# Two attention layers on eight cores: the short tail of the keys as whole fp32 tiles of 32 rows by 64 columns

### What is the reference?

```python
q = left @ Wq; k = right @ Wk; v = right @ Wv          # first attention, one head, 154 keys, 256 wide
y = softmax(q @ k.T / 16) @ v + left                   # (4, 1024, 256)
Qh, Kh, Vh = heads(y @ W_Q), heads(ctx @ W_K), heads(ctx @ W_V)   # second attention: 16 heads of 64, 154 keys
attn = softmax(Qh @ Kh.T / 8 + causal)
out = y + concat(attn @ Vh) @ W_O
result = layernorm(out) * gamma + beta
```

### What was edited?

The values' tail and the probabilities' tail are no longer cut in parts: each is copied whole, in one copy by ScalarE. For each of four heads there is one fp32 matmul on the 32 rows of its tail keys and its 64 columns. Both pairs of a group are attended in one call, the tails first and then the four main matmuls, and each pair has its own bank. The orders of the engines are changed to fit: `attend 0` (of the group) now comes after `scores 7 1`, and `attend 1` after `scores 11 1`, each followed at once by the next `scores`. The order in which ScalarE takes its other items stays, so `attend_hi 0` stays ahead of `exp 7 0`, and `attend_hi 2` ahead of `exp 11 0`.

```diff
@@ -50,40 +50,39 @@
         queries 1, scores 0 0, queries 2, scores 0 1, keep, scores 1 0, queries 3, scores 1 1, scores 2 0,
         values 0, scores 2 1, values 1, scores 3 0, turn 0, scores 3 1, turn 1, scores 4 0, scores 4 1,
         turn 2, queries 4, scores 5 0, turn 3, scores 5 1, queries 5, scores 6 0, turn 4, scores 6 1,
-        attend 0, scores 7 0, scores 7 1, attend 1, scores 8 0, turn 5, scores 8 1, queries 6, scores 9 0,
-        turn 6, scores 9 1, project 0 1, turn 7, scores 10 0, queries 7, project 1 0, scores 10 1, attend 2,
-        turn 8, scores 11 0, scores 11 1, attend 3, scores 12 0, turn 9, scores 12 1, project 2 0, turn 10,
+        scores 7 0, scores 7 1, attend 0, scores 8 0, turn 5, scores 8 1, queries 6, scores 9 0, turn 6,
+        scores 9 1, project 0 1, turn 7, scores 10 0, queries 7, project 1 0, scores 10 1, turn 8,
+        scores 11 0, scores 11 1, attend 1, scores 12 0, turn 9, scores 12 1, project 2 0, turn 10,
         scores 13 0, project 0 0, scores 13 1, project 2 1, turn 11, scores 14 0, project 1 1, scores 14 1,
-        project 3 1, turn 12, scores 15 0, attend 4, turn 13, attend 5, scores 15 1, project 3 0,
-        project 4 0, attend_half 6 0, turn 14, project 5 0, attend_half 7 0, turn 15, project 6 0,
-        project 7 0, project 5 1, attend_half 6 1, attend_half 7 1, project 4 1, project 6 1, project 7 1""",
+        project 3 1, turn 12, scores 15 0, turn 13, attend 2, scores 15 1, project 3 0, project 4 0,
+        turn 14, project 5 0, attend_half 0, turn 15, project 6 0, project 7 0, project 5 1, attend_half 1,
+        project 4 1, project 6 1, project 7 1""",
     "scalar": """
-        keys0_out, ctx_hi, wq_hi 0, values0_hi, exp0 0, exp0 1, exp0 2, exp0 3, keys_hi 0, wv_hi 0, turn0_hi,
-        keys_hi 1, keys_hi 2, wv_hi 1, wv_hi 2, y_hi 0, y_hi 1, wo_hi 0, wq_hi 1, wo_hi 1, keys_hi 3,
...
         queries_hi 5, exp 6 0, exp 6 1, attend_hi 0, wo_hi 2, exp 7 0, exp 7 1, attend_hi 1, turned_out 5,
+        exp 8 0, exp 8 1, queries_hi 6, turned_out 6, exp 9 0, exp 9 1, tail_out 1, exp 10 0, queries_hi 7,
         exp 10 1, attend_hi 2, turned_out 8, exp 11 0, exp 11 1, attend_hi 3, turned_out 9, exp 12 0,
...
@@ -97,9 +96,14 @@
 
     users, jobs = {name: [] for name in BANKS}, 0
     for kind, *at in ORDERS["tensor"]:
-        if kind in ("queries", "attend", "attend_half"):
+        if kind == "queries":
             users[f"job{jobs % 2}"].append((kind, *at))
             jobs += 1
+        elif kind in ("attend", "attend_half"):
+            for pair in range(2):
+                users[f"job{jobs % 2}"].append((kind, 2 * at[0] + pair) if kind == "attend" else
+                                               (kind, PAIRS - 2 + pair, *at))
+                jobs += 1
         elif kind == "scores":
             users[f"scores{at[1]}"].append((kind, *at))
         elif kind == "turn":
...
@@ -175,8 +179,7 @@
         keys = split("keys", [P, PAIRS, 2 * J])
         v_main = sb("v_main", [P, H * DK])
 
-        v_tail_hi2 = [sb(f"v_tail_hi{pair}", [P, G, PAIR], F32R) for pair in range(2)]
-        v_tail_rest = [sb(f"v_tail_rest{pair}", [P, G, PAIR], F32R) for pair in range(2)]
+        v_tail = sb("v_tail", [P, G, DK])
         qT = split("qT", [P, 4, N])
         exps = sb("exps", [P, RING, HG, J])
         probs = sb("probs", [P, RING, HG * JZ])
...
@@ -185,7 +188,7 @@
         wk_s, wv_s = (pt_main[:, n, :, :].rearrange("p h n -> p (h n)").rearrange("p (k n) -> p k n", k=KD)
                       for n in range(2))
 
-        pt_tail = [sb(f"pt_tail{pair}", [P, N], F32R) for pair in range(2)]
+        pt_tail = sb("pt_tail", [P, N])
         ctx_s = split("ctx", [P, KD, JM])
         cT = split("cT", [P, PAIRS, N])
 
...
@@ -471,19 +470,8 @@
 
             def values_tail_taken():
                 act.wait_ge(v_tail_ready, 1)
-                act.wait_ge(v_tail_blank, 4)
-                src = bank_of("values_tail")[:, 0:D].rearrange("p (g d) -> p g d", g=G)
-                for q in range(HG):
-                    r, o = slice(q * TR, (q + 1) * TR), (q % 2) * DK
-                    last = copy(v_tail_hi2[q // 2][r, :, o:o + DK], src[r, :, :])
-                last.then_inc(v_tail_hi, 1)
-
-            def repeat_values_tail():
-
-                act.wait_ge(v_tail_hi, 1)
-                for pair in range(2):
-                    copy(v_tail_hi2[pair][pair_rows(1 - pair)], v_tail_hi2[pair][pair_rows(pair)])\
-                        .then_inc(v_tail_twice, 1)
+                copy(v_tail[:, :, :], bank_of("values_tail")[:, 0:D].rearrange("p (g d) -> p g d", g=G))\
+                    .then_inc(v_tail_out, 1)
 
             def queries_taken(p):
                 act.wait_ge(queries_ready, p + 1)
...
@@ -525,9 +513,7 @@
                 if g >= 1:
 
                     act.wait_ge(attend_ready, 2 * g)
-                for pair in range(2):
-                    r = pair_rows(pair)
-                    copy(pt_tail[pair][r, cols], bank_of(*user)[r, cols]).then_inc(tail_hi, 1)
+                copy(pt_tail[:, cols], bank_of(*user)[:, cols]).then_inc(tail_out_done, 1)
 
             def attend_half_out(p, half):
                 act.wait_ge(attend_ready, PAIRS - 2 + 2 * half + p % 2 + 1)
...
@@ -639,14 +623,6 @@
                                                     ALU.mult, ALU.subtract)
                 last.then_inc(keys_lo, 1)
 
-            def values_tail_taken():
-                dve.wait_ge(v_tail_hi, 1)
-                src = bank_of("values_tail")[:, 0:D].rearrange("p (g d) -> p g d", g=G)
-                for q in range(HG):
-                    r, o = slice(q * TR, (q + 1) * TR), (q % 2) * DK
-                    last = lo(v_tail_rest[q // 2][r, :, o:o + DK], src[r, :, :], v_tail_hi2[q // 2][r, :, o:o + DK])
-                last.then_inc(v_tail_lo, 1)
-
             def queries_taken(p):
                 dve.wait_ge(q_hi, p + 1)
                 lo(qT[1][:, p % 4, :], bank_of("queries", p)[:, :], qT[0][:, p % 4, :]).then_inc(q_lo, 1)
...
@@ -684,13 +660,6 @@
                     dve.wait_ge(attend_ready, 2 * (g - 1))
                 dve.tensor_copy(pt_main[:, g % 2, :, t * P:(t + 1) * P],
                      bank_of("turn", s)[:, :].rearrange("p (h n) -> p h n", h=HG)).then_inc(main_out, 1)
-
-            def tail_out(user, g, cols=slice(0, N)):
-                for pair in range(2):
-                    r = pair_rows(pair)
-                    dve.wait_ge(tail_hi, 2 * (g + cols.start // (N // 2)) + pair + 1)
-                    lo(pt_tail[pair][pair_rows(1 - pair), cols], bank_of(*user)[r, cols], pt_tail[pair][r, cols])\
-                        .then_inc(tail_lo, 1)
 
             def attend_half_out(p, half):
                 dve.wait_ge(c_hi, PAIRS - 2 + 2 * half + p % 2 + 1)
...
@@ -942,30 +905,29 @@
                 pe.transpose(bank_of(*tail)[:, t * P:(t + 1) * P], probs[:, s % RING, HG * JM:], ident[:, :])\
                   .then_inc(tail_turned, 1)
 
-            def attend_tail(dst, g, pair, cols):
-
-                pe.matmul(dst, v_tail_hi2[pair][:, g, :], pt_tail[pair][:, cols], start=True, stop=False,
-                          skip_group_check=True)
-                pe.matmul(dst, v_tail_rest[pair][:, g, :], pt_tail[pair][:, cols], start=False, stop=False,
-                          skip_group_check=True)
-
-            def attend(p):
-                g, pair = divmod(p, 2)
-                if pair == 0:
-                    pe.wait_ge(main_out, NT * (g + 1))
-                pe.wait_ge(tail_lo, 2 * g + pair + 1)
-                if p == 0:
+            def attend_group(rows, g, cols):
+
+                for h in range(HG):
+                    r, a = slice(h * TR, (h + 1) * TR), h % 2
+                    pe.matmul(rows[h // 2][a * DK:(a + 1) * DK, 0:cols.stop - cols.start], v_tail[r, g, :],
+                              pt_tail[r, cols], start=True, stop=False, skip_group_check=True)
+                for h in range(HG):
+                    a = h % 2
+                    last = pe.matmul(rows[h // 2][a * DK:(a + 1) * DK, 0:cols.stop - cols.start],
+                                     v_main[:, (HG * g + h) * DK:(HG * g + h + 1) * DK],
+                                     pt_main[:, g % 2, h, cols], start=False, stop=True, skip_group_check=True)
+                    if a == 1:
+                        last.then_inc(attend_ready, 1)
+
+            def attend(g):
+                pe.wait_ge(main_out, NT * (g + 1))
+                pe.wait_ge(tail_out_done, g + 1)
+                if g == 0:
                     pe.wait_ge(values_out, 2)
-                    pe.wait_ge(v_tail_lo, 1)
-                    pe.wait_ge(v_tail_twice, 2)
-                free_bank("attend", p)
-                rows = bank_of("attend", p)
-                attend_tail(rows[:, :], g, pair, slice(0, N))
-                for a in range(2):
-                    h = 2 * pair + a
```

(79 more changed lines are left out.)

### Where does the old version spend its time?

How to read it: one execution, slowest core, us unless ns; L and a number is a source line. 1 busy time by engine, 2 the same in 40 slices (tenths; PEclk the granted TensorE clock), 3 DMA queues, 4 the chain that set the end, 5 groups by cost and what they waited for, 6 DMA issues and landing times.

```text
span 99.4 us, 1643 instructions; the slowest of 8 cores (96.3 to 99.4 us)
## 1 busy us (share of the span) xinstructions
PE 86.2 (87%) x526; PEld 67.7 (68%) x526; DVE 59.8 (60%) x143; ACT 66.2 (67%) x213; POOL 48.1 (48%) x62
## 2 busy tenths in 40 slices
PE   5972999498769999999989999999999999999800
PEld 5952959195547977878965589855999649795800
DVE  1000013698956869659794978766777718358581
ACT  5020004899796998989899989967999788371100
POOL 5999000066950145968613994684055582503030
PEclk9999589999999999999999999999999999999998
DMA  1989899995100000000000000000000000000113
GB/s 26 225 133 337 162 242 364 385 309 187 53 0 0 3 3 0 0 0 7 0 0 0 0 0 0 0 7 3 0 3 0 0 0 0 7 0 0 49 56 106
DMA packets 5064, 6.63 MB, mean 67 GB/s; under 512 B 320, under 2 KB 3264, under 8 KB 5056
## 3 DMA queue, kind: packets, MB, share of 16 engines
q1 hardware_dynamic: 5056, 6.53, 22.9%
HBM read 6.00 MB, written 0.52 MB: 66 GB/s over the span
## 4 chain that ended last, share of the span: by engine, by line
PE 61%; DMA 13%; ACT 10%; issue 5%; DVE 4%; SPq 3%; POOLq 1%; DVEq 0%; POOL 0%
PE scores L789 14%; DMA wq_raw<-wq_dram 13%; PE acc L789 12%; PE job L789 9%; PE turned_main L936 8%; PE job L966 6%; PE job L996 2%; PE job L947 2%; PE job L949 2%; ACT pt_tail L406 2%; DVE keys_lo L637 2%; PE turned_main L789 2%; ACT keys_hi L406 2%; ACT v_tail_hi L406 1%; ACT exps L503 1%
## 5 line engine op out<-in xcount | busy, mean ns | idle before, releaser
L354 POOL TENSOR_TENSOR probs<-exps,inv_sums 128x512 f32<-128x512 f32 (+1 forms) x32 | 21.7, 702 | 20.9 <-DVE inv_sums L670 20.8
L503 ACT ACTIVATE exps<-scores,neg_max 128x154 f32<-128x154 f32 x64 | 24.2, 390 | 2.9 <-DVE neg_max L664 1.7
L664 DVE TENSOR_REDUCE neg_max<-scores 128x2 f32<-128x308 f32 x32 | 15.1, 476 | 6.8 <-PE scores L789 6.2
L360 POOL TENSOR_TENSOR cT_lo<-pt_main,cT_hi 128x512 fp32r<-128x512 f32 x4 | 5.1, 1277 | 16.6 <-ACT cT_hi L406 16.6
L503 ACT ACTIVATION_READ_ACCUMULATOR exps<-scores,neg_max 128x1 f32 x64 | 13.0, 204 | 0.0
L789 PE MATMUL scores<-keys_hi,qT_hi 128*128 128x308 f32 x32 | 11.6, 363 | 0.8 <-ACT exps L503 0.6
L789 PEld LDWEIGHTS scores<-keys_hi,qT_hi 128*128 128x128 f32 x32 | 6.1, 190 | 6.1 <-issue 3.4
L936 PE MATMUL turned_main<-ident,probs 128*128 128x128 f32 x64 | 9.8, 276 | 0.2 <-ACT pt_main L406 0.2
L789 PE MATMUL scores<-keys_lo,qT_hi 128*128 128x308 f32 x32 | 9.7, 304 | 0.0
L789 PE MATMUL scores<-keys_hi,qT_lo 128*128 128x308 f32 x32 | 9.7, 303 | 0.0
L936 PEld LDWEIGHTS turned_main<-ident,probs 128*128 128x128 f32 x64 | 7.4, 140 | 2.8 <-issue 2.0
(11 more groups left out here) (136 smaller groups left out, 214.2 us busy)
## 6 DMA issues: line engine op xcount, KB each, us to landing
pt_main<-wk_dram SPq DMA_DIRECT2D x2, 512.0 KB, 11.0
wq_raw<-wq_dram SPq DMA_DIRECT2D x2, 512.0 KB, 13.4
pt_main<-wv_dram SPq DMA_DIRECT2D x2, 512.0 KB, 12.4
wo_raw<-wo_dram SPq DMA_DIRECT2D x2, 512.0 KB, 13.5
x_cols<-xT_dram SPq DMA_DIRECT2D x1, 512.0 KB, 7.9
out_dram<-yT SPq DMA_DIRECT2D x4, 128.0 KB, 1.8
wk_s<-wk_dram SPq DMA_DIRECT2D x1, 256.0 KB, 3.2
wq_s<-wq0T_dram SPq DMA_DIRECT2D x1, 256.0 KB, 6.9
```

The lines of the kernel that those rows point to most:

```text
L354: last = pool.tensor_tensor(dst, exps[:, s % RING, :, first:first + width], inv_sums[:, t, :].unsqueeze(2).broadcast_to([P, HG, width]), A ...
L360: return pool.tensor_tensor(dst, whole, hi.bitcast(F32), ALU.subtract)
L503: last = act.activation(exps[:, s % RING, h, :], bank_of("scores", s, pair)[:, a * J:(a + 1) * J], ACT.Exp, bias=neg_max[:, t, h:h + 1], a ...
L664: dve.tensor_reduce(neg_max[:, t, 2 * pair:2 * pair + 2], two, AX.X, ALU.max, negate=True)\
```

### How long did it take before?

| | |
|---|---|
| time, three runs, median | 101.97 us (101.52 to 102.03) |
| the profiled execution, first to last instruction of its slowest core | 99.4 us (cores: 96.3 to 99.4) |
| granted TensorE clock, mean of the dies | 0.968 and 0.973 of full speed |
| TensorE busy (matmuls) | 86.2 us, 87% |
| ScalarE busy | 66.2 us, 67% |
| VectorE busy | 59.8 us, 60% |
| GpSimd busy | 48.1 us, 48% |
| chain that ended last, TensorE's share | 61% |
| the same, DMA | 13% |
| the same, ScalarE | 10% |

### What was expected?

From about 35 us TensorE's own work was taken to bound the kernel, before that and in short gaps ScalarE. Terms -1.1 -0.8 -0.4 +1.6 +1.3 +0.2 gave +0.8 us; forecast 102.7 us, range 100.6 to 105.3.

### What happened to the run time?

Run time went up by 2.3%.

The changed kernel takes 104.16 us (103.90 to 104.39), the kernel before 102.00 us beside it: 1.0226 times the time, 95% interval 1.0177 to 1.0275, so 2.3 us slower. The ratios leave out single executions in which the cores of one die ran slower, so they are not exactly the quotients of the medians.

The account below looks back on a forecast made before the run.

Parts of the forecast that it names:

- Forecast gains of 2.3 us: Whole kernel: 1.1 and 0.8 us from less ScalarE copying, 0.4 us from fewer changes between attending and other work.
- losses of 3.1: Whole kernel: 1.6 us around the first group's attending, 1.3 at the next group, 0.2 at the end.
- ScalarE has less to copy ahead of the attending: Ahead of the first exponentials, three tail copies saved give 1.1 us; fewer repeats and probability-tail copies give 0.8 us.
- The stall behind the first group's attending: ScalarE needs 2.1 us while TensorE has 1.01 us: 1.1 us stall, plus 0.5 us for scores 7's banks.
- The same at the second group: At the next group's attending, the same stall with a turned copy of ScalarE added: 1.3 us lost.
- Fewer changes of form on TensorE: On TensorE, half as many changes between attending and other work give back some 0.4 us in all.
- results that come at once at the end: At the kernel's end both halves' results come at once, costing 0.2 us.
- The small tiles side by side: On TensorE, if a group's four small fp32 tail matmuls run side by side, the tail stays near 1.0 us.
- the dearer case (two at a time): On TensorE, small tiles running only two at a time: two times 1.01 us per group's tail, about 4 us more.
- The strongest way to be faster: ScalarE, 5 us lighter, gets ahead early and cuts 3.1 us of stalls to about 1.5: 101.1 us; faster overall 0.31.

Follow-up runs that it names:

- the second (1.0272 of 101.5 is 2.8 us): The unchanged changed kernel timed once more beside the kernel before, on another chip: 104.12 us against 101.53, ratio 1.0272 (1.0210 to 1.0334).

### Why the prediction of a slower kernel was right, and which terms were mis-sized

**The main cause.** The change is 2.3 us slower (ratio 1.0226, 1.0177 to 1.0275) because TensorE now does both pairs of a group and then wants a bank of scores that ScalarE has not emptied. ScalarE works down a fixed list, in which the copy of the first pair's result stands ahead of the exponentials of steps 7 and 11. It stands idle until that result comes, and then TensorE waits for it: 1.19 us before scores 8 0 and 1.16 us before scores 12 0. With the changed kernel's exponentials of these steps (and the turned copy of step 8) put ahead of that copy, and one maximum of VectorE put ahead to fit, it took 1.0046 times the time of the kernel before (1.0001 to 1.0091), and its last matmul ended 2.39 us earlier. The rest of the balance: the two groups attended in one go cost another 1.6 us, 1.4 of it in waits ahead of them and at their start, which stayed in that kernel too, and the lighter ScalarE gives 1.1 us back ahead of step 6.

The stall was forecast as a mechanism, and it is the mechanism that runs. The size was not forecast well. Forecast gains of 2.3 us stood against losses of 3.1, so the direction hung on a small difference of large terms. The forecast was 102.7 us (its own sum of +0.8 makes 102.8), 1.5 us short of the measured 104.16 though within the range: in the trace the gains are 1.2 us and the losses 4.0. The steps, in the trace of core 4:

- *ScalarE has less to copy ahead of the attending, forecast to give 1.1 + 0.8 us: 1.09 us in all. This is the step with the largest miss.* The copies that stood on the chain were 1.1 us long, but the first exponential came only 0.44 us earlier: it then waited 0.87 us for VectorE's maximum. Taking work off the chain uncovers the next condition of the same wait.
- *The stall behind the first group's attending, forecast at 1.1 us, with 0.5 us for scores 7, which stand ahead of the attending now: 1.19 and 0.78.* ScalarE's copy (0.49 from its start to the next item's), the W_O copy (0.62) and the exponentials (0.75) stand behind the first pair's result, and TensorE has only the second pair's main matmuls. With the W_O copy moved behind the exponentials the wait fell from 1.19 to 0.67 us, by the 0.52 that the item takes. The 0.78 are two waits for the exponentials of step 6 (0.55 and 0.23). The stretch from scores 6 0 to scores 8 0 grew by 1.97 us, the three waits together.
- *The same at the second group, forecast at 1.3 us: 2.00 measured.* The stall behind the attending is 1.16 us of it. What was left out is ahead of it: scores 11 1 waited 0.48 us for the exponentials of step 10, which attending used to cover, and the attending itself 0.20 us for the second bank, which VectorE's low part of the last queries held. A group attended in one go needs both banks at its start. The other 0.16 us are not traced to a wait.
- *Fewer changes of form on TensorE (from fp32 matmuls to others and back), forecast to give 0.4 us, less 0.2 for results that come at once at the end: no run takes them apart.* Behind scores 12 0, with the third and the fourth group, the kernel took 24.55 us where it took 24.63, although TensorE waited 0.2 us more there for a copy of ScalarE. In the two stretches before that the growth is the waits, and no gain of form shows beside them.
- *The small tiles side by side, forecast near 1.0 us for a group's tail: right.* The four fp32 matmuls of 32 rows by 64 columns (8 records of 587 to 638 ns) took 1.02 us together; two of 128 rows by 64 columns take 1.01 to 1.03. So all four run at the same time, and the dearer case (two at a time) did not come. The Trainium skill, page "TensorE: Matmul & The Clock Gate", section "Part 3: Packing small matmuls — row/col tiling", says that matmuls on different 32x32 tiles of the array run concurrently. This trace agrees with that for larger tiles, of which each two differ in rows and share their columns, with those 1.02 us.
- *The strongest way to be faster, a lighter ScalarE that gets ahead:* it did not happen, because an engine that waits in order can't get ahead of the item it waits for. ScalarE stood idle 2.81 us before the first pair's copy and 3.08 us before the third's, with exponentials behind it in its list.

The four stretches add up: 1.09 us gained up to scores 6 0, 1.97 and 2.00 lost up to scores 8 0 and scores 12 0, 0.08 gained behind them, so +2.80 us. That is at the upper edge of the first measurement and at the middle of the second (1.0272 of 101.5 is 2.8 us).

What the parts are worth by themselves: with the kernel before and nothing changed but TensorE's order, it was 4.7 us slower (1.0462, 1.0405 to 1.0518), 4.75 in the trace; the new tails take 1.95 us off that. Most of these 1.95 us stand elsewhere than at the stall: 1.1 ahead of step 6 and 1.9 behind scores 12 0, where the old tails kept VectorE and, through it, GpSimd late. In between the changed kernel loses 1.0 us more, with stalls of 1.19 and 1.16 us before scores 8 0 and 12 0 where that kernel has 0.37 and 0.34: there the second pair's tail still stands behind the first pair's result and covers part of ScalarE's work, here all four tails stand ahead of it. With the new tails and the old order it was slower too (1.0158, 1.0095 to 1.0221), as four tails issued together waited 1.26 us for the second bank. What the tails would give with the old order and no such wait was not tried.

### What carries over to other kernels?

When work of one engine is merged or moved, go through the order of every engine that feeds it back: whatever waits for the moved work now also delays all that stands behind it in that list. Here the items which free TensorE's next bank belonged ahead of the copy that waits. Count both what stands behind the moved work and what it used to cover ahead of it, and ask which buffers a merged step wants at its start.

### What did the runs show of the hardware?

Four fp32 matmuls on tiles of 32 rows by 64 columns, in two PSUM banks, with each two of them on the same columns and output partitions, took 1.02 us for 512 columns each, as long as two on tiles of 128 by 64. So whole fp32 on small tiles costs TensorE nearly the same as four fp32r matmuls on the full array (0.23 to 0.24 us each, 0.94 together). A copy by ScalarE of 512 columns took 600 ns over 128 partitions and 593 over 64. The granted clock was 1.00 from 30 to 94 us of core 4 in both kernels, so it has no part in the difference there.
